# Row maxima of the next batch element paired with the scores of this one, without a lag

## The edit

For periods i of 2 and more, `lag(i)` is 0: `max_pair(i+1, n)` comes right behind `score_pair(i, n)`, from the first pair on, and nothing of it is left behind the scores. This concerns periods 2 to 6, the last period having no next element. The first three pairs of maxima (heads 0 to 5) take turns on banks 3 and 4 alone, so that each pair waits until both heads of the pair before have been reduced; bank 5 holds the h2 transposes at that time. From head 6 on three banks are in turn. On VectorE the reading of the h2 transposes (`h2T_whole`) moves from ahead of the first row maximum to ahead of the fifth, and `mlp_scaled` from behind row maximum 5 to behind row maximum 9. The banks of the MLP's first product are renumbered.

```diff
         def f1_bank(c, m):
-            return (S_BANKS[1] if c == B - 1 else ACC) if m == 0 else M_BANKS[m % 3]
+            if m == 0:
+                return S_BANKS[1] if c == B - 1 else ACC
+            return M_BANKS[m % 3 if c == 0 else m - 1]
+
+        def lag(i):
+            return LAG if i < 2 else 0
+
+        def max_bank(b, n):
+            if b == 0:
+                return M_BANKS[n % 2]
+            if lag(b - 1):
+                return M_BANKS[n % 3]
+            return M_BANKS[n % 2 if n < 6 else (n + 2) % 3]
...
             for i in range(B):
                 c = i - 1
-                if i >= 1:
+                if i == 1 or i == B - 1:
                     h2T_whole(i - 1)
                 for n in range(NH):
+                    if lag(i) == 0 and i < B - 1 and n == 4:
+                        h2T_whole(i - 1)
                     if i + 1 < B:
                         row_max(i + 1, n)
                     if i == 0 and n == 3:
                         k_low(B - 2, ACC)
-                    if n == 5 and i >= 2:
+                    if n == 9 - lag(i) and i >= 2:
                         mlp_scaled(i - 2)
...
-                if n >= len(banks) - 1:
-                    pe.wait_ge(sm_read, NH * b + n + RT - len(banks))
+                if b == 0 or (not lag(b - 1) and n < 6):
+                    if n >= 2:
+                        pe.wait_ge(sm_read, NH * b + n)
+                elif n >= 2:
+                    pe.wait_ge(sm_read, NH * b + n - 1)
...
-                if n == 2 and b >= 2:
+                if b >= 2 and n == (2 if lag(b - 1) else 6):
                     pe.wait_ge(h2T_hi, b - 1)
                     pe.wait_ge(h2T_f_ready, b - 1)
...
-                    if n >= LAG and more:
-                        max_pair(i + 1, n - LAG)
+                    if n >= lag(i) and more:
+                        max_pair(i + 1, n - lag(i))
...
-                if more:
+                if lag(i):
                     max_pair(i + 1, NH - LAG)
                 values(i, SET - 1, 0)
                 values(i, SET - 1, 1)
-                if more:
+                if lag(i):
                     max_pair(i + 1, NH - LAG + 2)
```

More of the change, by code:

```diff
@@ L772, in h2T_whole, with row_max @@
                 whole_of(h2T_f, banks, a, M_G2, M_B2, a + 3).then_inc(h2T_f_ready, 1)
-            def row_max(b, n, banks=M_BANKS):
+            def row_max(b, n):
                 g, e, r = place(n)
                 dve.wait_ge(sm_done, 8 * b + n // 2 + 1)
-                dve.tensor_reduce(negmax[:, :, r * NE * G + e * G + g], bank2(banks[n % len(banks)]),
+                dve.tensor_reduce(negmax[:, :, r * NE * G + e * G + g], bank2(max_bank(b, n)),
                                   AX.X, ALU.max, negate=True).then_inc(sm_read, 1)
@@ L868, in early_max @@
                     n = EARLY_MAX[b][place_]
-                    row_max(0, n, M_BANKS[:2])
-                    row_max(0, n + 1, M_BANKS[:2])
+                    row_max(0, n)
+                    row_max(0, n + 1)
             for b in range(FRONTS):
@@ L995, in early_max @@
                 if place_ in EARLY_MAX.get(b, ()):
-                    max_pair(0, EARLY_MAX[b][place_], M_BANKS[:2])
+                    max_pair(0, EARLY_MAX[b][place_])
             def h1_transpose(b):
@@ L1088, in project_v, with max_pair @@
                     m.then_inc(v_done, 1)
-            def max_pair(b, n, banks=M_BANKS):
+            def max_pair(b, n):
                 if n == 0:
@@ L1108, in max_pair @@
                         row = r * ROWS
-                        m = pe.matmul(PS[:, banks[(n + r) % len(banks)], t * P:(t + 1) * P],
+                        m = pe.matmul(PS[:, max_bank(b, n + r), t * P:(t + 1) * P],
                                       q_stack[b % 2][row:row + MROW, e, g, t * 128:(t + 1) * 128],
```

## What the kernel has to compute

```python
x = x + relu(x @ Wd_b.T + bd) @ Wu_b.T + bu          # Wd_b, Wu_b: weights per batch element
g1, b1, g2, b2, a1, a2 = split(cond)                 # conditioning per batch element
h = layernorm(x) * g1 + b1
q, k, v = split(h @ W_qkv.T + b_qkv)                 # 16 heads
o = softmax(q @ k.T / sqrt(16)) @ v
x = x + (o @ W_o.T + b_o) * a1
h = layernorm(x) * g2 + b2
x = x + (gelu_tanh(h @ W_f1.T + b_f1) @ W_f2.T + b_f2) * a2
```

## The kernel as it stood

| what | value |
|---|---|
| time, median of 3 | 339.92 us |
| the profiled execution, its own time | 340.44 us |
| its span in the profile | 338.6 us |
| TensorE matmul (PE) busy | 307.7 us, 91% |
| weight load (PEld) busy | 237.7 us, 70% |
| VectorE (DVE) busy | 209.3 us, 62% |
| ScalarE (ACT) busy | 207.2 us, 61% |
| GpSimd (POOL) busy | 105.9 us, 31% |
| one row maximum (DVE, L777), mean | 686 ns, 128 of them |
| one exponential (ACT, L646), mean | 598 ns, 128 of them |
| one scores matmul (PE, L1133), mean | 329 ns, 256 of them |
| one maxima matmul (PE, L1109), mean | 300 ns, 256 of them |

### Profiler output for the unedited kernel

How to read it: one execution, slowest core, us unless ns; L and a number is a source line. 1 busy time by engine, 2 the same in 40 slices (tenths; PEclk the granted TensorE clock), 3 DMA queues, 4 the chain that set the end, 5 groups by cost and what they waited for, 6 DMA issues and landing times.

```text
span 338.6 us, 6716 instructions
## 1 busy us (share of the span) xinstructions
PE 307.7 (91%) x2644; PEld 237.7 (70%) x2644; DVE 209.3 (62%) x418; ACT 207.2 (61%) x416; POOL 105.9 (31%) x98
## 2 busy tenths in 40 slices
PE   0499888997899999999999999999999999999996
PEld 0132226886678857769868878977977977967995
DVE  0022225875599786786786787686787777721753
ACT  0232114556375794659768777777886886886661
POOL 4000054653253290380431332233233143143220
PEclk9979999999799999999999999999999999999999
DMA  6999999949999406926526515516606501001010
GB/s 245 426 421 421 421 388 409 415 131 145 367 150 292 169 7 117 282 67 96 64 75 101 77 64 100 90 61 101 94 27 132 95 8 57 2 5 62 1 33 31
DMA packets 18624, 52.89 MB, mean 156 GB/s; under 512 B 2961, under 2 KB 5649, under 8 KB 15137
## 3 DMA queue, kind: packets, MB, share of 16 engines
q1 hardware_dynamic: 18592, 52.47, 54.2%
HBM read 41.82 MB, written 10.50 MB: 155 GB/s over the span
## 4 chain that ended last, share of the span: by engine, by line
PE 69%; DMA 13%; ACT 6%; DVE 6%; issue 2%; SPq 2%; POOL 1%; ACTq 0%; DVEq 0%; POOLq 0%
PE PS L951 34%; PE PS L1151 9%; PE PS L1133 7%; DMA ring<-wdelta_in 6%; PE PS L1109 5%; PE PS L1253 4%; DMA k_stack<-qk_scr 3%; DMA base<-base_in 2%; DMA qk_scr<-qk_parts 2%; PE PS L982 2%; ACT h2T_hi L489 2%; PE PS L1161 2%; SPq L262 1%; PE PS L975 1%; PE PS L989 1%
## 5 line engine op out<-in xcount | busy, mean ns | idle before, releaser
L777 DVE TENSOR_REDUCE negmax<-PS 128x2 f32<-128x512 f32 x128 | 82.4, 686 | 18.9 <-PE PS L1109 16.3
L646 ACT ACTIVATE probs<-PS 128x512 f32<-128x512 f32 x128 | 69.5, 598 | 29.4 <-PE PS L1133 28.6
L367 POOL TENSOR_TENSOR rs<-ve,neghalf 128x2 f32<-128x2 f32 x16 | 13.8, 863 | 90.8 <-DVE ve L712 90.3
L951 PE MATMUL PS<-wf_hi,g_hi 128*128 128x256 f32 x128 | 38.8, 303 | 0.0
L951 PE MATMUL PS<-h2T_hi,wf_hi 128*128 128x256 f32 x124 | 38.1, 308 | 0.0
L1253 PE MATMUL PS<-ring,hbd 128*32 128x512 f32 x128 | 26.5, 698 | 11.9 <-DMA base<-base_in 11.4
L951 PE MATMUL PS<-wf_lo,g_hi 128*128 128x256 f32 x128 | 36.2, 283 | 0.0
L951 PE MATMUL PS<-wf_hi,g_lo 128*128 128x256 f32 x128 | 36.1, 282 | 0.0
L951 PE MATMUL PS<-h2T_lo,wf_hi 128*128 128x256 f32 x124 | 34.9, 282 | 0.0
L951 PE MATMUL PS<-h2T_hi,wf_lo 128*128 128x256 f32 x124 | 34.9, 281 | 0.0
L1151 PE MATMUL PS<-probs,v_all 128*32 128x256 f32 x512 | 34.3, 385 | 0.2 <-ACT probs L646 0.2
(11 more groups left out here) (139 smaller groups left out, 667.1 us busy)
## 6 DMA issues: line engine op xcount, KB each, us to landing
ring<-wdelta_in SPq DMA_DIRECT2D x15, 1024.0 KB, 17.4
qk_scr<-qk_parts SPq DMA_DIRECT2D x7, 1024.0 KB, 7.4
q_stack<-qk_scr SPq DMA_DIRECT2D x48, 128.0 KB, 4.8
k_stack<-qk_scr SPq DMA_DIRECT2D x48, 128.0 KB, 5.1
wf_f<-wf_in SPq DMA_DIRECT2D x2, 1024.0 KB, 14.8
a<-a_scr SPq DMA_DIRECT2D x8, 256.0 KB, 3.2
out<-X SPq DMA_DIRECT2D x7, 256.0 KB, 2.5
ring<-wdelta_in SPq DMA_DIRECT2D x2, 512.0 KB, 19.6
```

What stands on the lines that cost most here:

```text
L367: pool.tensor_tensor(rs[:, :], ve[:, :], neghalf[:, :], ALU.pow).then_inc(rs_ready, 1)
L646: act.activation(probs[s % 2][:, j].rearrange("p t q -> p (t q)"), bank(S_BANKS[n % 3]), ACT.Exp, scale=DH ** -0.5).then_inc(exp_done, 1)
L777: dve.tensor_reduce(negmax[:, :, r * NE * G + e * G + g], bank2(banks[n % len(banks)]), AX.X, ALU.max, negate=True).then_inc(sm_read, 1)
L951: m = pe.matmul(out_, lhs[a], rhs[c], start=first and i == 0 and a == c == 0, stop=last and i == n - 1 and a == 1, **kw)
```

## Forecast, written ahead of the run

TensorE's issue order was taken to bound the periods. Net 1.2 + 0.3 - 0.25, about 1.2 us in each of five periods, 6 us more, gave 345.5 us, range 341.0 to 348.5 us.

## On the chip

Slower: a run takes 5.4% more time than it did.

The changed kernel takes 358.24 us, the median of 4 runs (356.22 to 359.85), against 340.05 us for the kernel before in the same comparison. The ratio is 1.054, with a 95% interval of 1.050 to 1.058: slower by 18 us. The profiled execution took 359.85 us, its span is 358.1 us.

A forecast was written before the change was run, and what follows sets the result against it.

The forecast's parts named there:

- The terms given, 1.2 + 0.3 - 0.25 us: Per changed period: 1.2 us new wait, 0.3 us later MLP scaling, less 0.25 us for cheaper places of the maxima.
- that TensorE would wait at the start of each period: Period start: TensorE reaches the second pair of maxima near 244.5, its two reductions end at 245.71; wait about 1.2 us.
- nothing gives the wait back later: Later in the period: the h2 transposes move back with the wait, so the exponentials behind them give nothing back.
- the forecast 1.2 us: Second pair of maxima, on the same two banks, waits about 1.2 us for two reductions of 686 ns behind h2's normalisation.
- that wait lies inside the same 1.2 us: First pair of maxima may wait for the k stack, landing at 243 to 244; claimed to add nothing to the 1.2 us.
- when the stack lands: Period start: k transfers issued until 239.5 land 4.8 us after issue, so at 243 to 244; scores begin at 242.50.
- The forecast saving of 0.25 us a period: Two pairs of maxima moved from behind the scores up beside score pairs: 0.13 us each saved, some 0.25 us a period.
- the MLP's scaling: On VectorE, its later place ahead of row maximum 10 costs perhaps 0.3 us a period.
- The other side: Normalisation and first two reductions early enough, second pair doesn't wait; only five times 0.25 us saved, ending at 338.6 us.

## Looking back

### Why the prediction was right in direction and wrong in size

The prediction said 345.5 us, 341.0 to 348.5 us, for a new wait of about 1.2 us at the start of each of five periods. The measured time is 358.24 us, outside that range. Each changed period lost 3.9 us on average, not 1.2. (The terms given, 1.2 + 0.3 - 0.25 us in five periods, make 6.25 us and so 346.2 us; that difference is of no weight here.)

**The main cause** is that the first pair of maxima in a period now comes right behind the first score pair and needs the next element's k stack, whose DMAs have not landed: TensorE stood idle 11.2 us for it in five periods, and after four of these idle stretches its clock was granted at half for 3 to 4 us, 1.3 us lost each time. With the k stack's DMAs issued earlier in the same kernel the time fell from 358.24 to 345.81 us, while the same edit left the kernel before where it was (339.88 against 339.20 us).

**Right: that TensorE would wait at the start of each period**, and that nothing gives the wait back later; every one of the five changed periods is longer, by 2.66 us or more. A score pair with a pair of maxima still takes 0.66 us, as before. But the forecast 1.2 us were for the second pair of maxima, which was to wait for two reductions. In the changed kernel that wait is 0.25 us, in four of five periods; the long one is at the first pair. So the direction came out right mostly by another wait than the one forecast.

**Wrong: "that wait lies inside the same 1.2 us".** The prediction treated the stack's wait and the reductions' wait as two bounds on one moment, of which the later counts. They are a chain: the stack must land before the first pair, the first pair before its reductions, and these before the second pair. The reductions could not begin when the normalisation of h2, ahead of them on VectorE, had ended; they waited 1.39 us more for the first pair. Where the second pair was put at 3.2 us after the period's start, it came at 4.58 us. With the k stack's DMAs issued earlier the forecast mechanism does show: the reductions began as soon as the normalisation ended, and TensorE waited for them at the second pair, but 0.6 us and not 1.2, with the scores themselves 0.4 us late. That this kernel took 345.81 us, all but the forecast time, is chance: its loss is made of other waits too, at the scores and at the periods' ends.

**Mis-sized: when the stack lands.** The median of 4.8 us from issue to landing was added to the last issue, though TensorE waits for all six DMAs, so for the last to land. In the kernel before, the slowest had taken 5.9 us, which gives 2.9 us after the period's start. The changed kernel's took up to 6.1 us, and the first pair of maxima started 2.7 us after the period did, where 0.5 to 1.5 us had been allowed. The trace shows that the end of the transfer isn't the end of the wait. These are stretches of the changed kernel's period that starts at 255.12: from and to, length, then the busy time of TensorE's matmuls, its weight loads, VectorE, ScalarE and GpSimd, the granted clock, the DMA share and GB/s.

```profile
256.00:256.50 0.50, 0.00 (x0) 0.00 (x0) 0.27 (x1) 0.50 (x2) 0.20 (x1) 1.00 0.38 41
256.50:257.00 0.50, 0.00 (x0) 0.00 (x0) 0.47 (x2) 0.25 (x1) 0.00 (x0) 1.00 0.01 0
257.00:257.80 0.80, 0.00 (x0) 0.00 (x0) 0.00 (x0) 0.00 (x0) 0.75 (x1) 1.00 0.00 0
```

The DMA engines are quiet from 256.5 (share 0.01, then 0.00), and TensorE goes on at 257.82, 1.3 us later. The Trainium skill, in "DMA: Bandwidth & Descriptors", section "Anatomy of one DMA — SWDGE (gpsimd) path", puts most of a DMA's fixed cost of about 2 us into the receipt of the last write, behind which the semaphore is updated; these DMAs are issued by SyncE, not by that path, and the 1.3 us of quiet agree in kind.

**Missed: the clock.** The prediction counted only the wait itself. In four periods the idle stretch behind the first scores, 2.0 to 2.7 us, was followed by a granted clock of 0.50 instead of 1.00, which came 1.4 to 2.3 us after TensorE was busy again. These periods took 30.55 us on average, the fifth, at full clock and with a wait shorter by 0.26 us, 28.96 us. With 18 matmuls of no use in place of the idle time the first pair of maxima came as late (2.78 us after the period's start), but the clock stayed at 1.00 in all five periods, and the kernel took 354.07 us, a ratio of 1.043 to the kernel before instead of 1.054. So the idleness makes the falls; why the fifth idle stretch, 2.02 us, had none while one of 1.97 us had, no run shows. The Trainium skill, in "TensorE: Matmul & The Clock Gate", section "Part 1: The HAM clock gate (the "warmup" mystery)", says that half rate is the default and that activity releases it; the 1.00, 0.50 and 1.00 of this trace, behind idleness in four periods, agree.

**Missed: the end of the period.** The forecast saving of 0.25 us a period, from moving the pairs of maxima away from the last values, overlooked that they covered ScalarE's chain of copies, table load and GELU. The transposes of o wait 0.5 us for it in each period, 2.6 us in all. With one of the two pairs put back behind the last values that wait was gone, but for 0.2 us in one period.

**Wrong, but small: the MLP's scaling.** Its later place on VectorE was given 0.3 us a period. The pair of maxima behind it shows no wait in the trace (scores at 269.52, maxima at 269.86, the usual distance).

**The other side.** The prediction's best case for no loss needed the normalisation and the reductions to be early enough. With the maxima one pair behind the scores, and the k stack's DMAs earlier, TensorE waited neither for the stack nor for the reductions, but 2.4 us in five periods for the negated maxima's DMAs, and the kernel took 340.98 us, still 0.55% (0.3 to 0.8%) above the kernel before.

Together, in the profiled run: 11.2 us for the stack, 4 x 1.3 = 5.3 us for the clock, 4 x 0.25 = 1.0 us for the reductions and 2.6 us at the ends are 20.1 us. The spans differ by 19.5 us. The cheaper places of the pairs were to save 5 x 0.25 = 1.25 us, which is more than the 0.6 us between; no run measured that saving apart.

### What to carry to other kernels

Lag between two uses of an engine is also slack for the transfers that feed the later one: before work is moved earlier, list every producer that it waits for, and take the last landing of a group of DMAs, not the median. Waits in a row add up where one releases the work that the next waits for; only waits that end at the same instruction overlap. And an idle stretch of 2 us on TensorE may cost more than itself: look at the granted clock in the microseconds behind it.

### What the runs showed of the hardware

- Four idle stretches of 1.97 to 2.68 us between dense matmuls were followed by a half clock of 3 to 4 us, one of 2.02 us was not, so the length alone doesn't decide; and the mean clock changed from run to run of the same kernel (0.967 or 0.976). The same places filled with matmuls had no fall. Waits of up to 1.0 us, in the kernels with the k stack early or with one pair of lag, left it at 1.00 in the profiled runs. The fall came 1.4 to 2.3 us after TensorE was busy again, so it slows work that has nothing to do with the wait.
- Large DMAs put ahead of two of 8 KB on the same queue made the scores wait for the small ones: 0.4 us in one period of the kernel without lag, 0.8 us at most in the one with one pair of lag.
